# Graph attention stage of a two-layer GPS network: the loop over edge groups rolled up by chunk, and the order of work inside a group changed

## The edit

On VectorE the order inside a group n was: `early(n)`, `multiply(n+1)`, `weigh(n)`, the visits of n, `scores(n+1)`, `late(n)`. It becomes: `multiply` and `scores` of n+1 together, `early(n)`, the visits of n, `late(n)`, `weigh(n+1)`. ScalarE takes the exponential of n+1 ahead of its slice of the branch, not behind it. A visit now waits until the sum of the visit before it is done, and does so ahead of its add as well as its one-hot. GpSimd no longer looks at TensorE's count of sums: VectorE counts a new semaphore up when it comes to the visits of the next group, and GpSimd waits for that. On VectorE, ScalarE and TensorE the 80 written-out groups become a loop of 5 trips over a body of 16 groups, with indices and most waited-for counts held in registers; GpSimd's program stays written out.

```diff
--- before.py
+++ after.py
@@ -2088,7 +2088,7 @@
         unit = ph.ps("unit", [128, 2, 512])
         o_bank = ph.ps("o_bank", [128, 512])
 
-        s_node, s_zero = ph.sem("node"), ph.sem("zero")
+        s_node, s_zero, s_free = ph.sem("node"), ph.sem("zero"), ph.sem("free")
         s_got = [ph.sem(f"got{s}") for s in range(GATHERED)]
         s_dst, s_dfree = [ph.sem(f"dst{s}") for s in range(2)], ph.sem("dfree")
         s_apart, s_pick, s_pickv, s_picked, s_qk = (ph.sem(x) for x in ("apart", "pick", "pickv", "picked", "qk"))
@@ -2113,8 +2113,7 @@
                 for g in range(G + 1):
                     s = g % GATHERED
                     if g >= GATHERED:
-                        first, count, before = group_bounds(pool, m, g - GATHERED + 1)
-                        pool.wait_ge(s_total, before + LATE)
+                        pool.wait_ge(s_free, g - GATHERED + 2)
                         pool.sem_inc(s_pace, 1)
                     for j in range(J):
                         pool.indirect_dma_start(
@@ -2218,7 +2217,7 @@
                         j = s - LAST
                         t = c * J + j
                         act.wait_ge(s_f, t + 1)
-                        if j == 0 and c:
+                        if j == 0:
                             act.wait_ge(s_mixed, c * 32)
                             act.sem_inc(s_pace, 1)
                         act.activation(fx[:, j, :], o_bank[0:R, 0:C], ACT.Copy).then_inc(s_raw, 1)
@@ -2246,11 +2245,15 @@
                 one_hots(1, 0, 1, group_bounds(act, m, 1))
                 weights(0, 0)
                 one_hots(2, 1, 0, group_bounds(act, m, 2))
-                for n in range(G):
-                    part(n // PERIOD, n % PERIOD)
-                    bounds = group_bounds(act, m, n + 3)
-                    weights(n + 1, (n + 1) % GATHERED)
-                    one_hots(n + 3, (n + 3) // 2, (n + 3) % 2, bounds)
+                with act.Fori(0, CHUNKS) as c:
+                    a_.enter(c, 1)
+                    for s in range(PERIOD):
+                        n = c * PERIOD + s
+                        bounds = group_bounds(act, m, n + 3)
+                        weights(n + 1, (s + 1) % GATHERED)
+                        part(c, s)
+                        one_hots(n + 3, c * (PERIOD // 2) + (s + 3) // 2, (s + 3) % 2, bounds)
+                a_.leave(CHUNKS)
 
             @block.tensor
             def _(pe):
@@ -2345,35 +2348,34 @@
                 pe.wait_ge(s_node, 3)
                 pick_q(0, group_bounds(pe, m, 0))
                 pick_q(1, group_bounds(pe, m, 1))
-                for n in range(G):
-                    c, s = divmod(n, PERIOD)
-                    ahead = group_bounds(pe, m, n + 2)
-                    bounds = group_bounds(pe, m, n)
-                    part(c, s, False)
-                    pick_q(n + 2, ahead)
-                    part(c, s, True)
-                    sums(n, n % GATHERED, bounds)
+                with pe.Fori(0, CHUNKS) as c:
+                    for s in range(PERIOD):
+                        n = c * PERIOD + s
+                        ahead = group_bounds(pe, m, n + 2)
+                        bounds = group_bounds(pe, m, n)
+                        part(c, s, False)
+                        pick_q(n + 2, ahead)
+                        part(c, s, True)
+                        sums(n, s % GATHERED, bounds)
 
             @block.vector
             def _(dve):
                 v, b = Chain(dve, s_v), Chain(dve, s_b)
 
-                def multiply(g):
-                    s = g % GATHERED
-                    dve.wait_ge(s_got[s], (g // GATHERED + 1) * (16 * J))
+                def scores(g, i, s):
+
+                    dve.wait_ge(s_got[s], (i + 1) * (16 * J))
                     dve.wait_ge(s_picked, g + 1)
                     dve.tensor_tensor(qk[:, :].rearrange("p (j c) -> p j c", j=J),
                                       picked[:, :, :].rearrange("p b c -> p (b c)")[:, 0:J * C]
                                       .rearrange("p (j c) -> p j c", j=J), gkv[s][:, :, 0:C], ALU.mult)\
                         .then_inc(s_qk, 1)
-
-                def scores(g):
                     dve.wait_ge(s_qk, g + 1)
                     v.link(dve.tensor_reduce(score[:, :], qk[:, :].rearrange("p (k d) -> p k d", d=HD), AX_X, ALU.add))
                     dve.tensor_scalar(score[:, :], score[:, :], 10.0, -10.0, ALU.min, ALU.max).then_inc(s_score, 1)
 
-                def weigh(g):
-                    s = g % GATHERED
+                def weigh(g, s):
+
                     dve.wait_ge(s_exp, g + 1)
                     rows = gkv[s][:, :, C:2 * C].rearrange("p j (h d) -> p j h d", h=X8)
                     dve.tensor_tensor(rows, rows, repeat_last(gkv[s][:, :, 2 * C:C + W], HD), ALU.mult)\
@@ -2381,12 +2383,15 @@
 
                 def visits(n, s, bounds):
                     first, count, before = bounds
+                    dve.wait_ge(s_total, before + LATE)
+                    dve.sem_inc(s_pace, 1)
+                    dve.sem_inc(s_free, 1)
                     with dve.Fori(0, count) as k:
                         visit = dve.snap(before + k)
                         tile = dve.snap(nc.s_assert_within(first + k, 0, T - 1))
+                        dve.wait_ge(s_total, visit + LATE)
+                        dve.sem_inc(s_pace, 1)
                         adder.add(visit, tile)
-                        dve.wait_ge(s_total, visit + (LATE - 1) + ((k + 31) >> 5))
-                        dve.sem_inc(s_pace, 1)
                         dve.scalar_tensor_tensor(out=hot[:, s % 2, :, :], in0=repeat_mid(m.row_no[0:R, :], J),
                                                  scalar=node[:, bass.ds(tile, 1)],
                                                  in1=repeat_last(m.edge_dst[:, n, :], R),
@@ -2450,19 +2455,23 @@
                 dve.memset(total[:, :, :], 0.0).then_inc(s_zero, 1)
                 dve.wait_ge(s_zero, 2)
                 dve.wait_ge(s_node, 3)
-                multiply(0)
-                scores(0)
+                scores(0, 0, 0)
+                weigh(0, 0)
                 adder = Adder(nc, dve, "ab", summed, total, s_total, s_added, lag=LATE, ring=LATE)
-                for n in range(G):
-                    c, s = divmod(n, PERIOD)
-                    early(c, s)
-                    multiply(n + 1)
-                    weigh(n)
-                    bounds = group_bounds(dve, m, n)
-                    visits(n, s, bounds)
-                    scores(n + 1)
-                    late(c, s)
-                first, count, before = bounds
+                with dve.Fori(0, CHUNKS) as c:
+                    v.enter(c, PERIOD)
+                    b.enter(c, 3 + 8 + 7 * J + 6)
+                    for s in range(PERIOD):
+                        n = c * PERIOD + s
+                        bounds = group_bounds(dve, m, n)
+                        scores(n + 1, c * (PERIOD // GATHERED) + (s + 1) // GATHERED, (s + 1) % GATHERED)
+                        early(c, s)
+                        visits(n, s, bounds)
+                        late(c, s)
+                        weigh(n + 1, (s + 1) % GATHERED)
+                v.leave(CHUNKS)
+                b.leave(CHUNKS)
+                first, count, before = group_bounds(dve, m, G - 1)
                 adder.finish(dve.snap(before + count), s_pace)
                 for s in range(GATHERED):
                     dve.wait_ge(s_got[s], 16 * J * len(range(s, G + 1, GATHERED)))
```

## What the kernel has to compute

```python
# attention over the edges (H = 8 heads of HD = 32)
score = jnp.einsum('ehd,ehd->eh', q[edge_dst], k[edge_src])
score = jnp.clip(score / math.sqrt(HD), -10.0, 10.0)
...
alpha = ex / den[edge_dst]                       # ex = exp(score - smax), den = segment sum of ex
wv = jax.ops.segment_sum(alpha[:, :, None] * v[edge_src], edge_dst, num_segments=n).reshape(n, C)
# the branch beside it: expmap0/logmap0, a convolution, batch norm, linear attention per row
out = jnp.einsum('ngde,ngdl->ngdl', vk, q)
out = out / (jnp.sum(v, -1, keepdims=True) + ATT_EPS)
```

## The kernel as it stood

| | before |
|---|---|
| median of 3 runs | 3407.01 us (3404.86 to 3413.5) |
| profiled execution, its time | 3413.5 us |
| its span in the profile | 3411.8 us |
| mean granted TensorE clock | 0.859 |
| PE / DVE / ACT / POOL busy, share of the span | 74% / 63% / 37% / 36% |
| gathers of this stage, POOL (L2120, two groups) | 405 DMAs, 524.0 us busy |
| one-hots of the visits, DVE (L2390) | 104, 90.1 us busy |

### One profiled run, no edit

The page is one execution under the profiler, slowest core; times in us unless marked ns, Lnnn a source line. Parts: engine busy times, 40 slices in busy tenths (PEclk is TensorE's granted clock), DMA queues, the critical chain, the costliest instruction groups (busy, mean ns, idle before and its releaser), DMA issues. The chain is left out here.

```text
span 3411.8 us, 62980 instructions
## 1 busy us (share of the span) xinstructions
PE 2540.0 (74%) x17412; PEld 2051.8 (60%) x17412; DVE 2133.1 (63%) x4254; ACT 1269.2 (37%) x2593; POOL 1238.6 (36%) x971
## 2 busy tenths in 40 slices
PE   6546555777579999766767686767655976999997
PEld 5424344666457777543656564656544865899986
DVE  7655455644468888754686867777775566444455
ACT  1432211311245455423535353444433343444441
POOL 0058786688400000002646464655623001211125
PEclk9968855888779999777979898888977986999998
DMA  5238574233100000044647465555634004466633
GB/s 142 84 85 222 143 206 122 67 82 83 42 19 19 10 18 18 25 148 126 159 112 170 121 163 131 152 149 141 160 94 117 0 0 162 147 237 226 236 121 87
DMA packets 251663, 387.61 MB, mean 114 GB/s; under 512 B 117456, under 2 KB 175661, under 8 KB 246878
## 3 DMA queue, kind: packets, MB, share of 16 engines
q0 software_dynamic: 151392, 170.67, 20.5%
q1 hardware_dynamic: 87224, 202.62, 18.9%
q10 hardware_dynamic: 12864, 12.06, 1.2%
HBM read 323.76 MB, written 60.56 MB: 113 GB/s over the span
## 5 line engine op out<-in xcount | busy, mean ns | idle before, releaser
L921 POOL DMA_INDIRECT ms_got<-gather,edge_src x400 | 531.1, 1328 | 164.7 <-issue 120.2
L2120 POOL DMA_INDIRECT xz_rows<-gather_kv,edge_src x205 | 257.5, 1256 | 220.5 <-PE ab_total L2292 165.2
L2120 POOL DMA_INDIRECT ab_gkv<-gather_kv,edge_src x200 | 266.5, 1333 | 187.6 <-PE ab_total L2292 132.9
L969 PE MATMUL ms_total<-ms_got,ms_hot 125*125 125x256 f16 x1040 | 177.3, 335 | 177.4 <-DVE ms_hot L942 126.8
L969 PEld LDWEIGHTS ms_total<-ms_got,ms_hot 125*125 x1040 | 150.3, 171 | 212.2 <-issue 211.8
L1635 ACT ACTIVATE ex_h<-ex_up,ex_now 128x313 f32<-128x313 f32 (+1 forms) x320 | 196.1, 613 | 196.7 <-PE ex_up L700 189.3
L3027 DVE CAST moe_hidden<-moe_h 128x256 f16<-128x256 f32 (+1 forms) x336 | 101.5, 302 | 203.6 <-ACT moe_h L2964 201.0
L2266 PE MATMUL ab_picked<-y_rows,ab_zeros 125*125 125x512 f16 (+1 forms) x246 | 73.8, 417 | 204.6 <-DVE ab_qk L2365 184.4
L1851 POOL MEMSET br_one<- 125x1 f16 x1 | 0.1, 106 | 604.4 <-POOLq L125 604.4
L2964 ACT ACTIVATE moe_h<-moe_up,wring 128x256 f32<-128x256 f32 (+1 forms) x336 | 163.1, 487 | 128.6 <-PE moe_up L700 85.7
L2275 PE MATMUL ab_picked<-y_rows,xz_rows 125*125 x1060 | 178.0, 329 | 35.6 <-issue 18.0
(11 more groups left out here) (527 smaller groups left out, 6090.3 us busy)
## 6 DMA issues: line engine op xcount, KB each, us to landing
wring<-wsplit SPq DMA_DIRECT2D x33, 2052.0 KB
ab_dsts<-in_dst SPq DMA_DIRECT2D x83, 305.2 KB
wsplit<-mix_split SPq DMA_DIRECT2D x32, 512.0 KB
mix_raw<-in_L_ffn_W1p SPq DMA_DIRECT2D x16, 512.0 KB
mix_raw<-in_L_ffn_W2p SPq DMA_DIRECT2D x16, 512.0 KB
results<-moe_made SPq DMA_DIRECT2D x32, 256.0 KB, 7.6
ms_got<-gather,edge_src POOLq DMA_INDIRECT x400
gather_kv<-qkv_out SPq DMA_DIRECT2D x5, 1120.0 KB
```

The source lines that it names most:

```text
L921: pool.indirect_dma_start(out=self.got[:, s, j, :], out_offset=None, in_=self.m.gather0, in_offset=bass.IndirectOffsetOnAxis(ap=self.m.edg ...
L969: ins = pe.matmul(self.total[:, visit % 2, 0:C], self.hot[:, visit % RING, j, :], self.got[:, s, j, p * C:(p + 1) * C], start=(j + p == 0) ...
L2120: pool.indirect_dma_start(out=gkv[s][:, j, 0:2 * C], out_offset=None, in_=m.gather_kv, in_offset=bass.IndirectOffsetOnAxis(ap=m.edge_src[: ...
```

## Forecast, written ahead of the run

No engine was taken as full in the 80 groups; a ring of waits sets the pace. Terms of +30, +10, -16 and +16 us sum to +40 us, giving 3447 us, range 3395 to 3505 us.

## Timing with the edit

The edit cost 2.7% of the run time.

The changed kernel takes 3501.22 us (median of 4 runs, 3497.75 to 3506.84) against 3408.31 us of the kernel before: a ratio of 1.0273, 95% interval 1.0253 to 1.0293. The profiled execution spans 3511.4 us against 3411.8 us. From the start of the first one-hot of a visit to the start of the last one the stage grew from 913.5 us to 1011.4 us, which is 97.9 of the 99.6 us; what comes behind it takes 881.4 us before and 880.4 us after.

The account below looks back on a forecast made before the run.

Parts of the forecast that it names:

- moving the weighing behind the visits changes no work: On VectorE, weighing placed after the visits adds no work, priced at nothing; ScalarE's exponential should be there in time.
- Release of the gather buffers by VectorE: Gathers start 2.9 us later, behind VectorE's next multiply and reduction; 0.5 to 0.6 us for each of 55 light groups, +30 us.
- a ring in which two groups cannot take less than 19.5 us: Light groups: release 3.2 us after a multiply starts, then 16.3 us from gather start to the multiply needing it.
- Add of a second visit behind the wait: In VectorE's visits, the add moves behind the wait for TensorE's sum: 24 times 0.42 us, +10 us.
- Multiply and scores ahead of the wait for ScalarE's joins: On VectorE, they can cover 3.2 us of each of 5 waits for joins, 21.2 us in all: -16 us.
- Registers of the rolled programs: Register arithmetic of the rolled loop, not priced by a profile row; an estimate of 0.2 us a group, +16 us.
- The strongest way to the other side: Gathers have slack, registers hide in waits, earlier scores and exponential help: about 3385 us; faster by over 0.3% given 0.15.

## Looking back

### Why the direction was right and the size wrong

The forecast was 3447 us, 40 us slower, and the kernel became 93 us slower (3408 to 3501 us). The direction held and the time lies just inside the range of 3395 to 3505 us; the size did not hold.

The main cause of the loss is work of VectorE's sequencer (registers, branches, semaphore counts) at the entry of a group's visits, which the new order lays open and to which the new release adds. Idle time ahead of the adds and one-hots rose from 118 to 230 us, by 112 us, and the part of it in which VectorE waited for nothing that the profile shows ("issue") from 8 to 121 us, in a stage that became 98 us longer. With the kernel's order as before and one wait put in so that the sequencer could not run ahead of the weighing, idle time ahead of the adds rose by 95 us and the time by 1.5%, about 51 us.

This cause does not hold the whole loss. The new order alone costs 0.2%, since it pays for what it opens, and the release alone 0.4%; but with the old order put back into the whole change the kernel gained 1.04%, about 35 us, and with the old release put back 1.19%, about 41 us. An estimate of the shares from these ratios: 0.2% for the order, 0.4% for the release and 0.8% for the two acting together, some 48 us; 0.8% for the loop (the programs of three engines rolled into 5 trips of 16 groups) alone, some 28 us; and 0.5% for the waits inside a visit, some 17 us. The sum is 2.7%, as measured. That the 0.8% belongs to order and release as a pair is not shown: no kernel had those two alone.

- The forecast said that moving the weighing behind the visits changes no work, and put it at nothing. This is the step that failed. It is true of busy time and false of the cover: multiply and weighing, 1.48 us each, ran while the sequencer prepared the visits, and the clip that took their place lasts 0.18 us. Where it stood open, this work took 0.88 us in the median with the new order alone (85 times), 1.08 us with the old order and the wait put in (104 times), and 1.33 us in the whole change (77 times). The Trainium skill, page "Perfetto Trace Analysis", section "DVE / Act Engine Instruction", says that the sequencer is ready for the next instruction as soon as it has pushed one into the wait queue; this case's trace agrees, as the add's registers were done at 2217.9 us under a weighing that ran to 2219.17 us.
- Release of the gather buffers by VectorE, +30 us, argued from a ring in which two groups cannot take less than 19.5 us. Alone it measured about 14 us, and VectorE did not wait longer for gathers (64 us against 72 us). In the full change the waits for gathers were 79 us, so the gathers had slack, as the forecast's own counter-argument said. Taking the release out of the full change gained 1.19%, about 41 us: 33 us less idle time ahead of the adds ("issue" fell by 44 us, the wait for TensorE rose by 11 us), and 15 us less ahead of the multiplies. That 41 us is near 30 us is luck: the mechanism was mostly another.
- Add of a second visit behind the wait, 24 times 0.42 us, +10 us. With the old waits put back the changed kernel gained 0.49% (0.1 to 0.9%), about 17 us. The sequencer's work for the add stands behind the wait too, and the term left that out: in the second visit of one group the wait ended at 2224.4 us and the one-hot started at 2225.4 us.
- Multiply and scores ahead of the wait for ScalarE's joins, -16 us. Right, and a little more: the 21.2 us of that wait went. The other gains of the new order by itself were larger, as one-hots and multiplies waited 59 us less; the forecast had no term for them. They are the reason that the order alone is nearly free.
- Registers of the rolled programs, +16 us at 0.2 us a group. The loop alone measured 0.8%, about 28 us, and not where it was put: idle time ahead of the adds rose by 5 us only (7.3 to 12.2 us), and TensorE stood still for 6.0 to 7.3 us at each of the four steps back to the head, 27 us in all.
- The strongest way to the other side (slack in the gathers, earlier scores and exponential, 3385 us) described the order alone well in its parts, but not in its sum: the order alone took 3424.58 us, as this way left out the open sequencer work too.

TensorE's clock fell with the losses. In the stage the mean granted clock went from 0.88 to 0.83 (the two levels are 1.2 and 2.4 GHz), and the same 3634 matmuls were busy for 703.0 us instead of 657.5 us. TensorE had stood idle longer for VectorE's one-hots, 87 us against 38 us. The kernel before with the one wait put in on VectorE shows the same with TensorE's program untouched: a granted clock of 0.86, and 681 us busy. How much of the 45 us lies on the path that sets the time was not separated, and so the share of each of the four parts stays open to that extent.

### What to carry to other kernels

Look for what an engine executes while its sequencer prepares the next loop, dynamic address or count: a reordering that puts a short instruction, or a wait for the engine's own result, in front of a loop can add the loop's entry to every pass, and no busy time shows it; the row to watch is "issue" ahead of the loop's first instruction. Prices of parts need not add when they act on one spot (0.2% and 0.4% alone, 1.04% and 1.19% inside the whole), so a change of several parts needs its pairs priced, above all where one part adds sequencer work and another uncovers it. Here the counter kept by the engine that finished the work was the cheaper release, although the later one had slack in the data: the other engine had to wait and count for it.

### What the runs showed of the hardware

- Entry of the visits' loop on VectorE up to its first add, where it stood open: 0.88 us (median, 85 times) with the new order alone, 1.08 us (104 times) with the old order and a wait for the weighing put in, 1.33 us (77 times) in the whole change, where one more wait and two semaphore counts stand at the entry; without these three it was 1.08 us (68 times). In the two groups read a row of fused register operations took 0.04 to 0.23 us, a semaphore count 0.02 us.
- The step back to the head of the rolled body of 16 groups left TensorE idle for 6.0 to 7.3 us at each of the four steps; with the groups written out these idle times were gone.
- VectorE's waits put down to gathers fell, from 72 to 64 us, when the release of the gather buffers moved to VectorE, while the kernel became 0.4% slower: the waits at one link of the ring did not price the change.
- TensorE's granted clock in the stage fell from 0.88 to 0.86 by one wait on VectorE alone, and its busy time for nearly the same matmuls (3634 and 3631) rose from 658 to 681 us.
